# Cross-attention kernel on one core: queries evicted ahead of the first exponent, key mask and norm-statistics work re-placed

**Profile.** How to read it: one execution, slowest core, us unless ns; L and a number is a source line. 1 busy time by engine, 2 the same in 40 slices (tenths; PEclk the granted TensorE clock), 3 DMA queues, 4 the chain that set the end, 5 groups by cost and what they waited for, 6 DMA issues and landing times.

```text
span 2292.6 us, 95386 instructions
## 1 busy us (share of the span) xinstructions
PE 1991.0 (87%) x40460; PEld 1689.0 (74%) x40460; DVE 1927.1 (84%) x2198; ACT 1127.4 (49%) x1596; POOL 1443.3 (63%) x744
## 2 busy tenths in 40 slices
PE   8999888898888988889889889898898988988983
PEld 7887777777777777777777777777777777777772
DVE  6998888888888888888888888788888888888886
ACT  4445455445454454555544454454545554545443
POOL 4666666566566665665666666666666566666664
PEclk9999999999998999999999999998999989999996
DMA  4545345454454454545545455444554545444534
GB/s 123 127 122 124 93 124 136 109 133 111 119 140 109 124 127 115 135 107 127 138 109 124 118 126 133 103 124 122 123 133 108 126 128 118 124 123 122 133 97 139
DMA packets 156873, 279.35 MB, mean 122 GB/s; under 512 B 57008, under 2 KB 58288, under 8 KB 156848
## 3 DMA queue, kind: packets, MB, share of 16 engines
q1 hardware_dynamic: 156848, 279.02, 49.0%
HBM read 111.16 MB, written 33.55 MB: 63 GB/s over the span
## 4 chain that ended last, share of the span: by engine, by line
PE 29%; issue 27%; DVE 22%; POOL 17%; ACT 2%; POOLq 1%; DVEq 1%; SPq 0%; DMA 0%; ACTq 0%
PE proj L328 11%; PE scores L328 10%; DVE soft L662 7%; POOL res L887 6%; DVE key_neg L637 6%; POOL soft L871 5%; POOL soft L866 5%; PE scores L422 5%; PE att L440 4%; DVE o_lo L652 4%; DVE total L680 3%; ACT q L517 2%; DVE inv_total L684 1%; POOL rstd L896 1%; DVE stats L706 1%
## 5 line engine op out<-in xcount | busy, mean ns | idle before, releaser
L866 POOL TENSOR_TENSOR soft<-soft,top 128x1024 f32<-128x1024 f32 x256 | 490.6, 1916 | 524.6 <-DVE top L670 524.5
L871 POOL TENSOR_TENSOR soft<-soft,inv_total 128x1024 f32<-128x1024 f32 x256 | 486.3, 1915 | 239.1 <-DVE inv_total L684 239.0
L524 ACT ACTIVATE v<-proj 128x512 f32<-128x512 f32 x256 | 139.1, 595 | 560.8 <-PE att L440 559.3
L328 PE MATMUL proj<-w_in_lo,ctx_hi 128*128 128x256 f32 x1024 | 235.5, 315 | 190.3 <-ACT q L517 182.8
L530 ACT ACTIVATE soft<-soft 128x1024 f32<-128x1024 f32 x256 | 269.9, 1054 | 219.2 <-POOL soft L866 216.4
L328 PEld LDWEIGHTS proj<-w_in_lo,ctx_hi 128*128 128x128 f32 x1024 | 183.7, 211 | 218.5 <-ACT q L517 195.1
L328 PE MATMUL proj<-ctx_hi,w_in_lo 128*128 128x512 f32 x1022 | 335.9, 410 | 5.2 <-POOL ctx_lo L861 4.3
L680 DVE TENSOR_REDUCE total<-soft 128x16 f32<-128x1024 f32 x256 | 306.9, 1199 | 27.2 <-ACT soft L530 27.2
L328 PE MATMUL proj<-ctx_hi,w_in_hi 128*128 128x512 f32 x1022 | 321.7, 396 | 0.0
L328 PE MATMUL proj<-ctx_lo,w_in_hi 128*128 128x512 f32 x1022 | 321.0, 395 | 0.0
L670 DVE TENSOR_REDUCE top<-soft 128x16 f32<-128x1024 f32 x256 | 312.4, 1220 | 8.8
(11 more groups left out here) (75 smaller groups left out, 3293.4 us busy)
## 6 DMA issues: line engine op xcount, KB each, us to landing
softT<-soft SPq DMA_DIRECT2D x1024, 128.0 KB, 2.4
mask<-mask_dram SPq DMA_DIRECT2D x128, 256.0 KB, 3.4
x_raw<-x_dram SPq DMA_DIRECT2D x64, 512.0 KB, 6.4
out_dram<-res SPq DMA_DIRECT2D x64, 512.0 KB, 2.7
ctx_raw<-ctx_dram SPq DMA_DIRECT2D x63, 512.0 KB, 6.6
key_mask<-mask_dram SPq DMA_DIRECT2D x128, 64.0 KB, 4.1
res<-w_in_t_dram SPq DMA_DIRECT2D x3, 256.0 KB, 5.6
res<-w_in_t_dram SPq DMA_DIRECT2D x1, 768.0 KB, 6.8
```

Source lines behind the costliest of these rows:

```text
L328: mm = nc.tensor.matmul(dst, w, m, start=(j == 0), stop=(j == len(products) - 1))
L866: nc.gpsimd.tensor_tensor(by_side(soft[l], hf), by_side(soft[l], hf), per_key(top[:, l, hf, :]), ALU.subtract).then_inc(shifted, 1)
L871: nc.gpsimd.tensor_tensor(by_side(soft[l], hf), by_side(soft[l], hf), per_key(inv_total[:, l, hf, :]), ALU.mult).then_inc(divided, 1)
```

**Starting point.**

| | before |
|---|---|
| median of 3 | 2299.39 us (2297.49 to 2303.96) |
| profiled execution, its time / its span | 2294.45 us / 2292.6 us |
| TensorE (PE) busy | 1991.0 us, 87% |
| VectorE (DVE) busy | 1927.1 us, 84% |
| ScalarE (ACT) busy | 1127.4 us, 49% |
| GpSimd (POOL) busy | 1443.3 us, 63% |
| mean granted clock of TensorE | 0.936 |
| one GpSimd subtract or multiply of a half unit (L866, L871) | 1.92 us |
| one exponent of a half unit (L530) | 1.05 us |

**Reference program.**

```python
def chunk_attn(q, k, v, masks, W_in, b_in, W_out, b_out):     # q = k = v = context
    # proj: t.transpose(0, 2, 1) @ W.T + b, reshaped to [N, chunks, 64, heads, 32]
    scores = einsum('bnqhd,bnkhd->bnhqk', proj(q), proj(k)) / sqrt(32)
    scores = scores + where(key_mask > 0, 0.0, -1e9)
    out = einsum('bnhqk,bnkhd->bnqhd', softmax(scores), proj(v))
    return (out @ W_out.T + b_out).transpose(0, 2, 1) * masks

for layer in (0, 1):
    out = chunk_attn(ctx, ctx, ctx, mask, *weights[layer]) + x
    mu, var = mean(out, axis=2), mean(square(out - mu), axis=2)
    x = (out - mu) * rsqrt(var + 1e-5)
```

**Change tried.** ScalarE stores the second queries of unit u+1 ahead of the first exponent of unit u, and normalises layer 1 after the exponents of the first unit of a block instead of between them. GpSimd instead of VectorE turns the key mask into an addend (`make_key_neg`); GpSimd adds the layer-1 residual of a block at the head of the next block rather than at the end of the block, and VectorE takes its statistics later in that next block, ahead of an eviction. The aggregation of a batch entry and its inverse deviation move into the first unit of the next block. TensorE's first projection of a new context block does all passes over ctx_hi before it waits for ctx_lo.

```diff
@@ -329,8 +329,20 @@
                 if filled is not None:
                     mm.then_inc(filled, 1)
 
-            def project(l, what, m, bank, filled):
+            def project(l, what, m, bank, filled, fresh=None):
                 cols = slice((what * KT + m) * P, (what * KT + m + 1) * P)
+                if fresh is not None:
+                    pe.wait_ge(ctx_hi_ready, fresh + 1)
+                    for k in range(KT):
+                        for j, w in enumerate((w_in_lo[l], w_in_hi[l])):
+                            nc.tensor.matmul(proj[:, bank, :], w[:, k, cols], ctx_hi[:, k, :],
+                                             start=(k == 0 and j == 0), stop=False)
+                    pe.wait_ge(ctx_lo_ready, fresh + 1)
+                    for k in range(KT):
+                        mm = nc.tensor.matmul(proj[:, bank, :], w_in_hi[l][:, k, cols], ctx_lo[:, k, :],
+                                              start=False, stop=(k == KT - 1))
+                    mm.then_inc(filled, 1)
+                    return
                 passes(proj[:, bank, :],
                        [(w[:, k, cols], c[:, k, :]) for w, c in
                         ((w_in_lo[l], ctx_hi), (w_in_hi[l], ctx_lo), (w_in_hi[l], ctx_hi)) for k in range(KT)],
@@ -371,14 +383,15 @@
                            v_filled if j == 1 else None)
 
 
-            def fill_qk(u, l, m, bank):
+
+            def fill_qk(u, l, m, bank, fresh=None):
                 if m == 0:
 
                     reached(pe, v_stored, 2 * u - 1 + bank)
                 else:
 
                     pe.wait_ge((k_stored, q_stored)[bank], 2 * u + 1)
-                project(l, 1 - bank, m, bank, (k_filled, q_filled)[bank])
+                project(l, 1 - bank, m, bank, (k_filled, q_filled)[bank], fresh)
 
             def fill_v(u, l, half):
 
@@ -446,12 +459,10 @@
                 u = 2 * i + l
                 attend(u - 2, l)
                 score(u)
-                if l == 1:
-
-                    pe.wait_ge(ctx_lo_ready, i + 2)
                 for m in range(KT):
                     for bank in range(2):
-                        fill_qk(u + 1, 1 - l, m, bank)
+
+                        fill_qk(u + 1, 1 - l, m, bank, i + 1 if l == 1 and m == 0 and bank == 0 else None)
                 for half in range(HALVES):
                     fill_v(u + 1, 1 - l, half)
                 for m in range(KT):
@@ -553,8 +564,6 @@
 
             def act_unit(i, l, n=None, norm0=False, norm1=False):
                 def normalise_meanwhile(m):
-                    if l == 0 and norm1:
-                        normalise(1, i - 1 - RES_RING, n - 1, m, norm1_done)
                     if l == 1 and norm0:
                         normalise(0, i - 1 - LAG, n - 1, m, norm0_done)
 
@@ -567,12 +576,15 @@
                 store_q(u + 1, 1 - l, 0)
                 normalise_meanwhile(0)
                 store_k(u + 1, 1 - l, 1)
+                store_q(u + 1, 1 - l, 1)
                 exponentials(u, l, 0)
-                store_q(u + 1, 1 - l, 1)
                 normalise_meanwhile(1)
                 exponentials(u, l, 1)
                 if l == 0 and exists(i + 1, BLOCKS):
                     split_ctx_hi(i + 1)
+                if l == 0 and norm1:
+                    for m in range(KT):
+                        normalise(1, i - 1 - RES_RING, n - 1, m, norm1_done)
 
             def act_block(i, n=None, norm0=False, norm1=False):
                 for l in range(LAYERS):
@@ -631,15 +643,6 @@
 
         @block.vector
         def _(dve):
-            def make_key_neg(i):
-                dve.wait_ge(keymask_loaded, 32 * (i + 1))
-                for s in range(SIDES):
-                    nc.vector.tensor_scalar(key_neg[:, s],
-                                            key_mask[:, :, s * SQ:(s + 1) * SQ]
-                                            .rearrange("p (f c) k -> p f c k", f=HALVES).unsqueeze(3)
-                                            .to_broadcast([P, HALVES, HALF_PAIRS, KT, SQ]),
-                                            0.0, NEG, ALU.is_le, ALU.mult).then_inc(key_neg_ready, 1)
-
             def store_o_lo(u, l, g):
 
                 dve.wait_ge(o_hi_stored, 2 * u + 2)
@@ -656,6 +659,7 @@
 
             def mask_scores(u, l, hf):
                 dve.wait_ge(scores_filled, u + 1)
+                dve.wait_ge(key_neg_ready, SIDES * ((u - l) // 2 + 1) if isinstance(u, int) else u - l + SIDES)
 
                 if exists(u - 2, UNITS):
                     dve.wait_ge(softT_moved[l], 64 * (u - l))
@@ -723,7 +727,8 @@
 
 
 
-            def dve_block(i, b=None, norm0=False, norm1=False, layers=range(LAYERS)):
+
+            def dve_block(i, b=None, added=None, recycled=False, after=None, layers=range(LAYERS)):
                 r = i - 1
                 before = b is not None
                 for l in layers:
@@ -733,9 +738,6 @@
                     for hf in range(HALVES):
                         mask_scores(u, l, hf)
                         maxima(u, l, hf)
-                    if l == 1 and exists(i + 1, BLOCKS):
-
-                        make_key_neg(i + 1)
                     if exists(u - 2, UNITS):
                         for g in range(KT):
                             store_o_lo(u - 2, l, g)
@@ -746,20 +748,19 @@
                     if l == 1 and before:
                         dve.wait_ge(x_added, r + 1)
                         statistics(0, r, b)
+                    if l == 0 and added is not None:
+                        dve.wait_ge(res1_added, r - LAG)
+                        statistics(1, r - LAG - 1, added)
+                    if l == 0 and after is not None:
+                        after()
                     if before:
-                        if l == 1 and norm1:
+                        if l == 1 and recycled:
 
                             dve.wait_ge(res1_added, r - ATT_RING + 1)
                         elif l == 0 and exists(r - 1, BLOCKS):
 
                             dve.wait_ge(x_added, r)
                         take_out(l, r)
-                    if l == 1 and norm0:
-                        dve.wait_ge(res1_added, r - LAG + 1)
-                        statistics(1, r - LAG, b)
-                if exists(i + 1, BLOCKS):
-                    dve.wait_ge(key_neg_ready, SIDES * (i + 2))
-
             nc.vector.memset(masked_out[:, 0, 0:2 * P], 0.0).then_inc(warm_ready, 1)
             dve.sem_inc(w_taken, TAKEN)
             for n, what in enumerate((1, 0, 2)):
@@ -781,27 +782,30 @@
 
                 dve.wait_ge(w_hi_ready, n + 1)
                 nc.vector.tensor_tensor(lo[:], raw, hi[:].bitcast(f32), ALU.subtract).then_inc(w_lo_ready, 1)
-            make_key_neg(0)
-            dve.wait_ge(key_neg_ready, SIDES)
 
             NB = BLOCKS_PER_BATCH
-            for i in range(2):
-                dve_block(i, i - 1 if i > 0 else None)
+            dve_block(0)
+            dve_block(1, 0)
             with dve.Fori(2, NB + 1) as i:
                 dve_block(i, dve.snap(i - 1))
-            aggregate(0, [0], 2 * NB)
-            with dve.Fori(0, NB) as b:
-                dve_block(b + NB + 1, b, norm0=True)
-            aggregate(1, [0, 1], 6 * NB)
...
@@ -856,6 +860,18 @@
 
         @block.gpsimd
         def _(pool):
+            def make_key_neg(i):
+                pool.wait_ge(keymask_loaded, 32 * (i + 1))
+
+                reached(pool, masked, 4 * i)
+                pool.sem_inc(pool_waited)
+                for s in range(SIDES):
+                    nc.gpsimd.tensor_scalar(key_neg[:, s],
+                                            key_mask[:, :, s * SQ:(s + 1) * SQ]
+                                            .rearrange("p (f c) k -> p f c k", f=HALVES).unsqueeze(3)
+                                            .to_broadcast([P, HALVES, HALF_PAIRS, KT, SQ]),
+                                            0.0, NEG, ALU.is_le, ALU.mult).then_inc(key_neg_ready, 1)
+
             def split_ctx_lo(i):
                 pool.wait_ge(ctx_hi_ready, i + 1)
                 nc.gpsimd.tensor_tensor(ctx_lo[:], ctx_raw[:], ctx_hi[:].bitcast(f32), ALU.subtract)\
@@ -900,17 +916,22 @@
                 nc.gpsimd.tensor_tensor(neg_mean_rstd[:, lo:hi, :], neg_mean[:, lo:hi, :], rstd[:, lo:hi, :], ALU.mult)\
                   .then_inc(norm_ready, 1)
 
-            def pool_block(i, before=True, norm0=False, norm1=False):
+
+            def pool_block(i, before=True, added=False, recycled=False, after=None):
                 for l in range(LAYERS):
                     u = 2 * i + l
                     if l == 1 and before:
-                        add_x(i - 1, recycled=norm1)
+                        add_x(i - 1, recycled)
+                    if l == 0 and added:
+                        add_residual(i - 2 - LAG)
                     for hf in range(HALVES):
                         shift(u, l, hf)
-                    for hf in range(HALVES):
-                        divide(u, l, hf)
```

(84 more changed lines are left out.)

**Estimate beforehand.** TensorE and VectorE were taken to bound the kernel together, with TensorE setting the gain: 183 us of waits plus 73 us of clock, less 20 us, from 2299 to 2063, rounded to 2060 us; range 1990 to 2150 us.

**After the run.** The edit saved 10.3% of the run time.

The changed kernel took 2061.97 us (median of 4, 2060.65 to 2072.78) beside 2299.82 us for the kernel before: ratio 0.8974, 95% interval 0.8941 to 0.9007. It is 237.9 us faster.

What follows compares the result with a forecast made beforehand.

Steps and rivals of the forecast that it cites:

- TensorE's gap: Once per block TensorE stands still some 3 us until ScalarE evicts the second queries, 182.8 us in all.
- the shortened chain: Softmax chain on VectorE: 2.23 us key mask, 2.42 us residual wait, 1.29 us statistics fall away, 5.9 us per block.
- The step that failed: On ScalarE, second queries leave before the first exponent, so TensorE should find its bank free; 182.8 us of waits go.
- later exponents: On ScalarE, layer-1 exponents start about 1.5 us later, behind the queries, which eats part of the VectorE gain.
- The sum: TensorE sets the gain: 183 us of waits plus 73 us of clock, less 20 us, from 2299 to 2063 us.
- the wait for VectorE's evictions: TensorE's scores wait 42.6 us on VectorE's evictions; this was to grow, within 20 us that also covered the exponents.
- The give-back: 20 us returned for scores waiting longer on VectorE's evictions and for exponents that start later.
- The term of the clock: TensorE's matmuls run slower after the wait, clock about 0.80; half of the 147 us loss, 73 us, comes back.
- The way to the other side: Key mask takes several us per call on GpSimd, delaying divisions, transposes and attention; 0.5 us more per block gives 2330 us.

**Why the prediction was right.**

The forecast was 2060 us and the time 2061.97 us. The size was right; the way to it was right in part only. Two terms missed in opposite directions, and that they cancelled to within 2 us was luck.

**The main cause** of the gain is the new place of the layer-1 residual and its statistics (with the aggregation that follows them). In the kernel before, VectorE waited 2.42 us for GpSimd's residual at the end of each block, took 1.29 us of statistics, and only then transposed the softmax, with masks and maxima of the next unit, GpSimd's subtract and ScalarE's exponent all behind it. One such chain in the kernel before, ahead of TensorE's gap of 3 us; GpSimd stood idle until VectorE had the maxima, and ScalarE until GpSimd had subtracted them:

```profile
1190.70 1.29 DVE L706 BATCH_NORM_STATS2 stats<-res  x2 [2.41 <-POOL res L887]
...
1191.90 2.30 DVE L676 STREAM_TRANSPOSE soft<-soft 128x2048 f32<-128x2048 f32 x1
...
1196.64 1.91 POOL L866 TENSOR_TENSOR soft<-soft,top 128x1024 f32<-128x1024 f32 x1 [6.16 <-DVE top L670]
...
1198.59 1.06 ACT L530 ACTIVATE soft<-soft 128x1024 f32<-128x1024 f32 x1 [3.45 <-POOL soft L866]
```

Moving that work (and layer 1's normalisation, which has to go along) took the kernel from 2301.39 to 2069.12 us by itself, 232 us where the full change gives 238. That is 3.6 us per block, beside the 2.42 + 1.29 = 3.7 us that the prediction counted for it. With it, TensorE's waits no longer held the 182.8 us for the second queries, though ScalarE kept its old order. That wait was where a late chain showed; what made the period long was the chain.

From there the kernel took 2038.19 us with the key mask on GpSimd as well, 2032.96 us with TensorE's early start on ctx_hi (a step within the noise), and 2061.97 us with the new order on ScalarE, the full change. The shares depend on that order: with only the residual, statistics and aggregation put back in the changed kernel it took 2152.25 us, 90 us more, since the earlier queries and the mask on GpSimd then make up for a part of the late chain.

Layer 1's normalisation was never moved alone. In the timeline above ScalarE stood idle for 3.45 us ahead of the exponent, so in that block the normalisation, 0.80 us each time, didn't hold it; that it adds nothing elsewhere isn't shown.

**The key mask on GpSimd** was said to be part of the shortened chain, with its 2.23 us per block. It gives 31 us with the old order on ScalarE (2069.12 to 2038.19) and 37 us with the new (2099.15 to 2061.97), 0.5 to 0.6 us per block. The engine it left waits for part of that time anyway: with the mask back on VectorE in the changed kernel, VectorE's sums wait 68.5 us for the exponent instead of 131.2 us.

**The step that failed** is the first one: that the new order on ScalarE, second queries ahead of the first exponent, is what closes TensorE's gap, and that the shorter chain is needed so that the softmax doesn't hold TensorE up instead. In the kernel before, the order alone did take the wait away, but brought 89 us only (2210.49 us): 111.7 and 58.5 us of new waits on VectorE's and GpSimd's products came in its place. In the changed kernel it costs: with the first exponent ahead of the second queries again the kernel took 2032.96 us, 29 us less than the full change. With the chain early enough GpSimd's subtract is done before the second queries' eviction starts (in 82 of 90 units in the middle of the trace; in the block shown at 1207.16 and 1207.55 us), so the exponent put behind them starts late and delays VectorE's sums (waits of 131.2 against 75.5 us) and GpSimd's multiply (128.1 against 55.4 us). The prediction had seen later exponents, and gave 20 us for them together with waits on the evictions, but took them for the price of a step that was needed.

**The sum** took 183 us of waits and 73 us of clock, less 20. Measured, TensorE's idle time fell by 126 us and its busy time by 107 us, 234 us of span. The wait did vanish, but 38 us came back as a longer wait for the transposed softmax (58.8 against 20.6 us) and 19 us as new waits for the values' eviction (9.5 us) and the context's low part (9.1 us); the wait for VectorE's evictions, which was expected to grow, stayed (43.6 against 42.6 us). The give-back was too small and put in the wrong place: waits less give-back were to bring 163 us and brought 126. The term of the clock was too small: 73 us, half of (1 - 0.936) x 2293 us, where the same matmuls became 107 us cheaper. The two misses, 37 and 34 us, cancel.

**A cost not forecast** lies at the batch boundaries. Between 800 and 1400 us GpSimd's additions of x follow each other after 28.4 to 32.6 us in the changed kernel, but every fourth time after 34.4 to 35.8 us; before, it was 34.5 to 35.4 us, and 35.3 to 37.6 us every fourth time. The boundary blocks have gained least. The timeline at one boundary, after the change:

```profile
1057.02 0.63 DVE L717 BATCH_NORM_AGGREGATE mean_var<-stats 128x2 f32<-128x24 f32 x4
...
1058.31 1.03 POOL L912 TENSOR_TENSOR rstd<-var_eps,minus_half 128x4 f32<-128x4 f32 x1 [2.12 <-DVE var_eps L725]
...
1059.80 1.52 ACT L558 ACTIVATE res<-res,neg_mean_rstd,rstd  x2 [4.87 <-POOL neg_mean_rstd L916]
...
1061.51 2.31 DVE L680 STREAM_TRANSPOSE soft<-soft 128x2048 f32<-128x2048 f32 x1 [2.00 <-POOL soft L887]
```

The inverse deviation stands between the two multiplies of a unit and waits for the aggregation; the second multiply, the transpose and ScalarE's normalisation stand behind it (waits of 2.00 and 4.87 us). ScalarE's wait of this kind is 73.9 us in 16 times. With residual, statistics, aggregation and inverse deviation back at their old places in the changed kernel, a boundary took 34.0 to 34.5 us beside 32.2 to 32.9 us, 2 us more than the other blocks instead of 5. If the boundaries took no longer than the other blocks, the changed kernel would be some 70 us faster (an estimate: 15 boundaries, 4.9 us each). A third place wasn't tried.

**The way to the other side** asked for several us per call of the key mask on GpSimd. A call takes 1.07 us (median), and GpSimd, at 77% busy after the change, had the room.

**What to carry to other kernels.**

The largest wait of the busiest engine can be the place where a late chain becomes visible, and not the instruction to move: here the move at that place brought 89 us, and the one at the start of the chain 232 us. Follow the chain back to the engine that waits on the critical path for work that nobody needs soon, and move that work first. A reordering that helps while one chain is late can cost once the chain has been shortened, so each part of a combined change is worth undoing once in the finished kernel. Count a TensorE wait at its own length plus the slower matmuls behind it, but expect part of the length to come back at the next dependence (here 57 us of 183).

**What the runs showed of the hardware.**

The key mask operation on VectorE has two durations, 0.28 and about 2.03 us, for the same 128x256 elements (kernel before; min, median, max in ns, then the first and last start in us), while GpSimd takes 1.07 us:

```profile
L637 DVE TENSOR_SCALAR key_neg<-key_mask x128: 281/288/2036, 17.0 to 2207.0; 128x256 f32<-128x256 f32 x128
```

```profile
L869 POOL TENSOR_SCALAR key_neg<-key_mask x128: 1062/1069/1887, 12.9 to 1978.1; 128x256 f32<-128x256 f32 x128
```

The long one holds a wait inside the instruction. In the trace of the kernel before, 65 calls took up to 0.29 us, and GpSimd had no operation running when one of them started; the 63 others took 2.03 us, and each started while GpSimd subtracted and ended 0.15 us after the subtract did. So it is here (1194.37 + 2.00 against 1194.25 + 1.97), with the residual and what goes with it moved alone:

```profile
1194.25 1.97 POOL L884 TENSOR_TENSOR soft<-soft,top 128x1024 f32<-128x1024 f32 x1
1194.37 2.00 DVE L650 TENSOR_SCALAR key_neg<-key_mask 128x256 f32<-128x256 f32 x1
```

The Trainium skill, "SBUF — State Buffer", section "Who interferes with whom", says that VectorE's `tensor_scalar` can enter a mode that takes the ports it shares with GpSimd, and that the second to issue is then fully blocked. The trace agrees in time and length: GpSimd was the first to start all 63 times. That it is this mode isn't shown, since no run here varied the operation's form. VectorE's masking of the scores on 128x1024 elements ran beside a GpSimd operation in 191 of 256 cases and took 1.18 to 1.23 us in all of them, so not every VectorE operation is held. So the 2.23 us per block that VectorE was busy with the key mask held some 1.7 us of waiting for GpSimd, which no list of waits shows. The mask on VectorE at a place where GpSimd stands idle wasn't tried.
